# The experts' part added to a stored x1 + z by indexed accumulating transfers, in a fused graph and mixture-of-experts kernel

## What was changed

The graph stage writes x1 + z straight to the output tensor, in rows of 512 bytes, where it wrote rows of 2 KB to scratch. In the expert stage the reload of it goes, together with the wait of the SyncE queue ahead of that reload. VectorE copies the transposed result from PSUM to `fin` where it added the reloaded tile. GpSimd stores a unit by four indexed transfers (128 rows of 512 bytes each) which add `fin` to the rows of the output, in place of one plain store; the row numbers are made once by an iota in the setup, and the loop over the units is written out in GpSimd's program. The first store of each half waits until that half's x1 + z has landed.

```diff
--- before.py
+++ after.py
@@ -43,7 +43,6 @@
     v.s_dram = nc.dram_tensor("s_scratch", (MB, P, 2, MB, P), FP32, kind="Internal").ap()
     v.z_dram = nc.dram_tensor("z_scratch", (U, P, 2, CW), FP32, kind="Internal").ap()
     v.c_dram = nc.dram_tensor("c_scratch", (U, 3 * E, CW), FP32, kind="Internal").ap()
-    v.res_dram = nc.dram_tensor("res_scratch", (U, P, CW), FP32, kind="Internal").ap()
 
     v.x_units = x.rearrange("(h q) (n p) f -> h n p q f", q=Q, p=P)
     v.out_units = out.rearrange("(h q) (n p) f -> h n p q f", q=Q, p=P)
@@ -79,6 +78,7 @@
         v.d_inv = sb("d_inv", [P, MB], FP32)
         v.d_out = sb("d_out", [P, MB], FP32)
         v.deg_neg = sb("deg_neg", [P, MB], FP32)
+        v.row_of = sb("row_of", [P, 2, MB, Q], mybir.dt.int32)
 
 
         cursor[0] = (cursor[0] + 63) // 64 * 64
@@ -178,7 +178,6 @@
         v.b2_parts = sb("b2_parts", [3 * E, P], FP32R, at)
         v.z_e = [sb(f"z_e{i}", [P, 2, CW], FP32R, at) for i in range(2)]
         v.c_parts = [sb(f"c_parts{i}", [3 * E, CW], FP32R, at) for i in range(2)]
-        v.r_e = [sb(f"r_e{i}", [P, CW], FP32, at) for i in range(2)]
         v.o_t = sb("o_t", [P, CW], FP32, at)
         v.fin = [sb(f"fin{i}", [P, CW], FP32, at) for i in range(2)]
         v.c_all = [sb("c_all0", [P, E, CW], FP32, at), sb("c_all1", [P, E, CW], FP32, [stage_at[1]])]
@@ -449,7 +448,7 @@
 
 
 def setup_stage(nc, sem, v):
-    E, MB, CW, Q = v.E, v.MB, v.CW, v.Q
+    E, MB, CW, Q, N = v.E, v.MB, v.CW, v.Q, v.N
     low, up, s_tri, ident = v.low, v.up, v.s_tri, v.ident
 
     low_in = [sem(f"low_in{i}") for i in range(3)]
@@ -461,6 +460,7 @@
     col_added = sem("col_added")
     col_done = sem("col_done")
     zeroed = sem("zeroed")
+    v.rows_made = sem("rows_made")
     deg_step = v.deg_step = sem("deg_step")
     d_ready = v.d_ready = sem("d_ready")
     d_out_made = v.d_out_made = sem("d_out_made")
@@ -527,6 +527,9 @@
         pool.memset(v.col_sum[:, MB - 1, :], 0.0).then_inc(consts_made, 1)
         for e in range(E):
             pool.memset(v.rev_iota[:, :, e:e + 1], float(E - e)).then_inc(consts_made, 1)
+
+        pool.iota(v.row_of[:, :, :, :], pattern=[[Q * N, 2], [P, MB], [N, Q]], base=0,
+                  channel_multiplier=1).then_inc(v.rows_made, 1)
         pool.wait_ge(consts_made, 5 + E)
         pool.affine_select(out=ident[:, :], in_=ident[:, :], compare_op=ALU.not_equal, fill=1.0,
                            base=0, pattern=[[-1, P]], channel_multiplier=1).then_inc(consts_made, 1)
@@ -814,7 +817,7 @@
 
         def store_unit(u):
             sp.wait_ge(res_done, u + 1)
-            sp.dma_start(v.res_dram[unit(u)], v.res[:, :, :].rearrange("p q f -> p (q f)")).then_inc(res_out[half(u)], 16)
+            sp.dma_start(v.out_units[half(u), node_block(u)], v.res[:, :, :]).then_inc(res_out[half(u)], 16)
             sp.wait_ge(z_hi_done, u + 1)
             sp.wait_ge(z_lo_done, u + 1)
             sp.dma_start(v.z_dram[unit(u)], v.z_hl[:, :, :].bitcast(FP32)).then_inc(z_out[half(u)], 16)
@@ -947,7 +950,7 @@
 
         def store_last(u):
             act.wait_ge(res_done, u + 1)
-            act.dma_start(v.res_dram[unit(u)], v.res[:, :, :].rearrange("p q f -> p (q f)")).then_inc(res_out[1], 16)
+            act.dma_start(v.out_units[half(u), node_block(u)], v.res[:, :, :]).then_inc(res_out[1], 16)
             act.wait_ge(z_hi_done, u + 1)
             act.wait_ge(z_lo_done, u + 1)
             act.dma_start(v.z_dram[unit(u)], v.z_hl[:, :, :].bitcast(FP32)).then_inc(z_out[1], 16)
@@ -1148,7 +1151,6 @@
     z_in = [sem(f"z_in{i}") for i in range(2)]
     c_in = [sem(f"c_in{i}") for i in range(2)]
     c_all_in = [sem(f"c_all_in{i}") for i in range(4)]
-    r_in = [sem(f"r_in{i}") for i in range(2)]
     h_done = sem("h_done")
     gelu_done = sem("gelu_done")
     gated_done = sem("gated_done")
@@ -1218,9 +1220,6 @@
             for rows, part in (((0, 2 * E), (E, 3 * E)), ((2 * E, 3 * E), (E, 2 * E))):
                 sp.dma_start(v.c_parts[s][rows[0]:rows[1], :].bitcast(FP32),
                              unit_gates[:, part[0]:part[1], :].rearrange("a e n -> (a e) n")).then_inc(c_in[s], 16)
-            wait(sp, fin_done, u - 1)
-            sp.dma_start(v.r_e[s][:, :],
-                         v.res_dram[bass.ds(u, 1)].rearrange("a p n -> (a p) n")).then_inc(r_in[s], 16)
 
         for stored, count in v.half_stores[0]:
             sp.wait_ge(stored, count)
@@ -1236,17 +1235,24 @@
                 body(h, s, 2 * h + s)
 
     def gpsimd(pool):
-        def store(h, s, u):
-
+        out_rows = v.out.rearrange("b n f -> (b n) f")
+
+        def store(u):
+            s = u % 2
+            if u % MB == 0:
+                res_landed, count = v.half_stores[u // MB][0]
+                pool.wait_ge(res_landed, count)
             pool.wait_ge(fin_done, u + 1)
-            half, n = (0, u) if isinstance(u, int) else (u // MB, u & (MB - 1))
-            rows = v.out_units[bass.ds(half, 1), bass.ds(n, 1)]
-            pool.dma_start(rows.rearrange("a c p q f -> p (a c q) f"),
-                           v.fin[s][:, :].rearrange("p (q f) -> p q f", f=P)).then_inc(stored[s], 16)
-
-        over_units(pool, store)
+            for q in range(Q):
+                pool.indirect_dma_start(out_rows, bass.IndirectOffsetOnAxis(ap=rows[:, u * Q + q:u * Q + q + 1], axis=0),
+                                        v.fin[s][:, q * P:(q + 1) * P], None, compute_op=ALU.add).then_inc(stored[s], 16)
+
+        pool.wait_ge(v.rows_made, 1)
+        rows = v.row_of[:, :, :, :].rearrange("p h n q -> p (h n q)")
+        for u in range(U):
+            store(u)
         for s in range(2):
-            pool.wait_ge(stored[s], 16 * (U // 2))
+            pool.wait_ge(stored[s], 16 * Q * (U // 2))
 
     def tensor(pe):
         def up_product(s, u, e):
@@ -1356,9 +1362,8 @@
         def finish(u, s):
 
             dve.wait_ge(o_turned, u + 1)
-            dve.wait_ge(r_in[s], 8 * u + (16 - 8 * s))
-            wait(dve, stored[s], 8 * u - 8 * s)
-            dve.tensor_tensor(out=v.fin[s][:, :], in0=ps_t[:, :], in1=v.r_e[s][:, :], op=ALU.add).then_inc(fin_done, 1)
+            wait(dve, stored[s], 8 * Q * u - 8 * Q * s)
+            dve.tensor_copy(v.fin[s][:, :], ps_t[:, :]).then_inc(fin_done, 1)
 
         def body(h, s, u):
             known = isinstance(u, int)
```

## What the kernel has to compute

```python
def reference(x, adj, W, router_w, w1, b1, w2, b2):
    # graph layer
    HW = einsum('bnf,fo->bno', layernorm(x), W)
    A = relu((adj + adj.T) * 0.5)
    d = where(A.sum(1) > 0, A.sum(1) ** -0.5, 0)
    L = eye(N) - d[:, None] * A * d[None, :]
    x = x + relu(einsum('nm,bmo->bno', L, HW))         # x1
    # mixture of experts, 8 experts, 2 chosen per token
    z = layernorm(x)
    probs = softmax(z @ router_w.T)
    rw, re = top_k(probs, 2); rw = rw / max(rw.sum(-1), 1e-12)
    combine = zeros(tokens, 8); combine[token, re] = rw
    y = z
    for e in range(8):
        y = y + combine[:, e:e+1] * (gelu(z @ w1[e] + b1[e], exact) @ w2[e] + b2[e])
    return x + y                                       # x1 + z + experts' part
```

## Baseline

| what | value |
|---|---|
| median of 3 runs | 965.71 us (964.76 to 966.42) |
| profiled execution | 967.4 us, span in the trace 965.7 us |
| mean granted TensorE clock | 0.976 of full speed |
| TensorE busy (matmul) | 900.4 us, 93% of the span |
| VectorE busy | 645.8 us, 67% |
| ScalarE busy | 517.5 us, 54% |
| GpSimd busy | 310.2 us, 32% |
| DMA | 222.98 MB, mean 231 GB/s |
| HBM read / written | 157.89 MB / 64.49 MB |

### Profiler output for the unedited kernel

One profiled execution on the slowest core, in us unless ns is written; L12 is line 12 of the kernel. 1 busy time (PEld: TensorE's weight loads), 2 busy tenths in 40 slices (PEclk: granted clock), 3 DMA queues, 4 the chain that ended last, 5 costly groups with the idle time before them and its releaser, 6 DMA issues.

```text
span 965.7 us, 15348 instructions
## 1 busy us (share of the span) xinstructions
PE 900.4 (93%) x4446; PEld 728.1 (75%) x4446; DVE 645.8 (67%) x1558; ACT 517.5 (54%) x899; POOL 310.2 (32%) x312
## 2 busy tenths in 40 slices
PE   4776799999999999999999688999999999999996
PEld 4774588888787888878888566777777777777774
DVE  3987543657877533333424376888888888888886
ACT  3665233243444312122121366888888888888885
POOL 0699234564666544463444400000000000000000
PEclk9997899999999999999999779999999999999999
DMA  9983265585766247866666653777777777777771
GB/s 285 330 239 119 98 240 218 210 293 170 251 219 203 81 158 265 299 254 237 252 233 250 245 194 141 265 265 265 265 265 265 265 265 265 264 264 266 265 265 44
DMA packets 93022, 222.98 MB, mean 231 GB/s; under 512 B 8856, under 2 KB 59568, under 8 KB 81072
## 3 DMA queue, kind: packets, MB, share of 16 engines
q1 hardware_dynamic: 86752, 211.59, 62.2%
q0 software_dynamic: 2560, 8.39, 2.2%
q10 hardware_dynamic: 3664, 2.43, 0.9%
HBM read 157.89 MB, written 64.49 MB: 230 GB/s over the span
## 4 chain that ended last, share of the span: by engine, by line
PE 82%; DVE 6%; POOL 4%; issue 3%; ACT 2%; DMA 2%; DVEq 0%; ACTq 0%; SPq 0%; POOLq 0%
PE bank L906 11%; PE bank L908 11%; PE bank L907 11%; PE bank L1272 7%; PE bank L1259 6%; PE bank L1261 6%; PE bank L1260 6%; PE bank L1274 6%; PE bank L1273 6%; POOL col_sum L543 2%; PE bank L854 2%; PE bank L330 2%; DVE y_lo L699 2%; PE bank L862 2%; PE bank L1280 2%
## 5 line engine op out<-in xcount | busy, mean ns | idle before, releaser
L1348 DVE TENSOR_TENSOR gated<-c_all,act_h 128x512 f32<-128x512 f32 x256 | 177.0, 692 | 63.6 <-ACT act_h L1310 58.5
L1310 ACT ACTIVATE act_h<-bank,b_sb 128x512 f32<-128x512 f32 x256 | 176.6, 690 | 77.8 <-PE bank L1261 74.9
L1353 DVE TENSOR_TENSOR g_lo<-gated,g_hi 128x512 fp32r<-128x512 f32 x256 | 175.5, 685 | 0.1
L1317 ACT ACTIVATE g_hi<-gated 128x512 fp32r<-128x512 f32 x256 | 159.0, 621 | 1.7 <-DVE gated L1348 1.7
L1244 POOL DMA_DIRECT2D out<-fin x32 | 24.3, 761 | 387.2 <-DVE fin L1361 382.1
L906 PE MATMUL bank<-y_hi,stage 128*128 128x512 f32 x256 | 111.7, 436 | 3.7 <-DVE y_lo L699 3.6
L1272 PE MATMUL bank<-g_hi,w_hi 128*128 128x512 f32 x256 | 107.8, 421 | 3.7 <-DVE g_lo L1353 3.6
L1259 PE MATMUL bank<-z_e,w_hi 128*128 128x512 f32 x256 | 105.3, 411 | 5.6 <-DMA z_e<-z_scratch 5.6
L988 POOL TENSOR_TENSOR rstd<-var_eps,neg_half 128x4 f32<-128x4 f32 x32 | 48.5, 1516 | 180.4 <-DVE var_eps L1025 179.9
L906 PE MATMUL bank<-y,stage 128*128 128x512 f32 x256 | 104.5, 408 | 0.0
L993 POOL TENSOR_SCALAR z<-x,mv,rstd 128x128 f32<-128x128 f32 x128 | 101.4, 805 | 3.4
(11 more groups left out here) (118 smaller groups left out, 1588.6 us busy)
## 6 DMA issues: line engine op xcount, KB each, us to landing
c_all<-c_scratch SPq DMA_DIRECT2D x64, 1024.0 KB, 8.0
s_scratch<-stage SPq DMA_DIRECT2D x14, 2048.0 KB, 8.4
stage<-s_scratch SPq DMA_DIRECT2D x14, 2048.0 KB, 8.0
z_e<-z_scratch SPq DMA_DIRECT2D x32, 512.0 KB, 6.9
z_scratch<-z_hl SPq DMA_DIRECT2D x31, 512.0 KB, 2.7
x_raw<-in_x SPq DMA_DIRECT2D x32, 256.0 KB, 7.4
x_res<-in_x SPq DMA_DIRECT2D x32, 256.0 KB, 7.3
r_e<-res_scratch SPq DMA_DIRECT2D x32, 256.0 KB, 2.7
```

The source lines that it names most:

```text
L1310: act.activation(v.act_h[e % R][:, :], ps_h[e % 2][:, :], ACT.Gelu, bias=v.b1_sb[:, e:e + 1]).then_inc(gelu_done, 1)
L1317: act.activation(v.g_hi[e % R][:, :], v.gated[e % R][:, :], ACT.Copy).then_inc(hi_done, 1)
L1348: dve.tensor_tensor(out=v.gated[e % R][:, :], in0=v.c_all[s][:, e, :], in1=v.act_h[e % R][:, :], op=ALU.mult).then_inc(gated_done, 1)
L1353: dve.tensor_tensor(out=v.g_lo[e % R][:, :], in0=v.gated[e % R][:, :], in1=v.g_hi[e % R][:, :].bitcast(FP32), op=ALU.subtract).then_inc(lo ...
```

## A guess before measuring

TensorE was taken to set the expert stage's pace, leaving only the end to change: 4.0 us more for transfers, about 1 us saved at the gap, 0.5 us more landing, +3.5 us on 965.7, giving 969.2 us, range 965.6 to 982.0.

## Measured

New time over old: 1.0089, so slower.

The changed kernel took 973.48 us (median of 7 runs, 971.59 to 978.59), the kernel before 966.42 us (median of 7, 964.76 to 968.96). The medians are 7.1 us apart. The ratio of the executions is 1.0089, with a 95% interval of 1.0071 to 1.0107, which would be 8.6 us (6.9 to 10.3). The profiled spans are 974.0 and 965.7 us, 8.3 us apart. So the change costs some 7 to 9 us, about 1% of the time, and this is clear of the noise.

What follows compares the result with a forecast made beforehand.

Steps and rivals of the forecast that it cites:

- the middle of the expert stage is worth nothing: Expert stage, 620 to 930 us: TensorE busy all 310 us sets the pace; reload and four indexed transfers are off its path.
- the copy in place of the addition shortens a VectorE instruction: VectorE, expert stage: the copy shortens one 0.70 us instruction a unit, but VectorE, busy 271.33 of 310.00 us, is no limit.
- The price of the four transfers at the end: GpSimd after the last fin: four indexed transfers in a row, 1.2 us each, 4.8 us, which is 4.0 us more.
- The queue of the unit before: GpSimd at the end: the forecast counted only the last unit's four transfers and gave no term for the unit before.
- the issue gap of 1.30 us: Between the last fin and GpSimd's transfer: constant addresses in the written-out loop should save about 1 us.
- The landing: End of the span: read, add and write of the last rows may cost 0.5 us more.
- The strongest rival: End: gap vanishes, copy saves 0.2 us, indexed transfer 0.75 us or less; tail grows 0.8 us, 966.4 us; same: 0.30.
- this last rival: Expert stage: 512-byte accumulating rows crowd gates' loads or hold up VectorE, half a microsecond a unit, 982 us; slower overall: 0.63.

## Looking back

### Why the prediction was right in its direction and too small in its size

**The main cause.** The changed kernel is about 7 to 9 us slower (1.0089 times, 1.0071 to 1.0107) because GpSimd issues the last two units as eight indexed, adding transfers, one after the other, each 1.55 us of GpSimd with 0.30 us between them. VectorE's last tile was ready at 960.6 us in both kernels. Before, one transfer of 0.75 us followed it and the span ended at 965.7 us. After, GpSimd was still at work on the unit before until 963.1 us, took 7.1 us for the last unit's four transfers, and the span ended 3.5 us later, at 974.0. With one plain adding transfer in place of the four indexed ones in the last two units alone, and everything else of the change kept, the kernel took 966.27 us, 1.0002 times before (0.9989 to 1.0016). Its trace still has 0.9 us more behind the last tile than before (6.0 against 5.1 us), too little for these times to resolve.

**That the middle of the expert stage is worth nothing: right.** The prediction said that TensorE sets the pace there and that neither the reload that goes nor the transfers that come lie on its path. Before and after, TensorE was busy 310.00 of 310 us at a granted clock of 1.00, and the last tile `fin` started at 959.88 and 959.87 us. GpSimd's time in that window rose ninefold, from 18.80 to 168.36 us, and it cost nothing, since the four transfers of a unit take about 7.5 us there (four times 1.65 and three gaps of 0.30) of the 12.1 us that a unit lasts. The DMA share rose from 0.73 to 0.83, and the gates' loads still landed sooner, in 5.7 us where it had been 8.2. With the 120 indexed transfers of the first 30 units kept and only the last two units plain, nothing of the loss was left that the times resolve.

**That the copy in place of the addition shortens a VectorE instruction: wrong, and of no weight.** The copy from PSUM takes what the addition took (median ns, the lines of the tile view, before and then after):

```profile
L1361 DVE TENSOR_TENSOR fin<-bank,r_e x32: 683/684/692, 587.3 to 959.9; 128x512 f32<-128x512 f32 x32
```
```profile
L1366 DVE COPY fin<-bank x32: 682/684/693, 586.9 to 959.9; 128x512 f32<-128x512 f32 x32
```

**The price of the four transfers at the end: the right mechanism, mis-sized.** The prediction took 1.2 us for each, 4.8 us in all, from the 0.75 us of the plain store. They took 7.1 us: four times 1.55 and three gaps of 0.30. So each instruction was put 0.35 us too low, and the gaps between them at nothing. The row that it went by was of a transfer that neither adds nor is indexed. The runs take the two apart. With the addition left out an indexed transfer took 0.96 us at the end of the span and 1.09 us in the middle of the stage, where one with the addition took 1.55 and 1.57. A plain one with the addition took 1.28 us. So adding costs about 0.5 to 0.6 us for each instruction, and an indexed transfer of 128 rows costs 0.2 to 0.35 us more than a plain one of 512. The heaviest factor is that there are four of them. With 64 rows in place of 128 the instruction still took 1.41 us at the end of the span, 0.14 us less, and 1.57 us in the middle of the stage, no less. The Trainium skill, DMA: Bandwidth & Descriptors, section "Anatomy of one DMA — SWDGE (gpsimd) path", says of generating descriptors that many can be emitted before the incremental cost shows up. By that rule the number of rows should hardly matter, and the 0.14 us at most for 64 rows agree.

**The queue of the unit before: not seen.** The prediction had the last unit's transfers start as soon as its tile was ready, and counted on about 1 us saved from the issue gap of 1.30 us because the addresses are constants. The gap did go. Before, GpSimd began 1.69 us after the last tile; with plain adding transfers in the last two units it was 0.28 us, with them in every unit 0.69 us. That the constants do it was not tested by itself. But in the changed kernel GpSimd could not use it. The last two units' tiles come only 5.1 us apart (954.78 and 959.87 us), while in the steady stage they are 12.1 us apart; the unit before took GpSimd 7.3 us (955.75 to 963.08), so it was still being issued when the last tile was ready. The start came 1.1 us later than before instead of 1 us earlier, 2.1 us off the forecast. With the last unit plain and the one before it indexed the kernel took 969.73 us against 966.27 with both plain, and had 2.5 us more behind its last tile (8.5 against 6.0), which shows this wait by itself.

**The landing: about right.** The prediction allowed 0.5 us more for the rows that are read, added and written; it was 0.8 us (3.5 against 2.7 us behind GpSimd's last instruction). That is for a last transfer of 128 rows. One plain adding transfer of 512 rows needed 4.1 to 4.5 us, 1.4 to 1.8 more than the plain store. That is more than this form saves at the gap (1.0 to 1.4 us).

In sum the prediction had 3.5 us more than before. The transfers came out 2.3 us larger (7.1 less 4.8), the start 2.1 us later, the landing 0.3 us longer: 3.5 and 4.7 are 8.2, and the traces differ by 8.3 us.

**The strongest rival.** That an indexed transfer takes no more than the plain store's 0.75 us and the time stays at 966.4 us did not hold: it took 1.55 us. That the adding rows would crowd the gates' loads or hold up VectorE by half a microsecond a unit did not hold either: these loads landed sooner, and the last tile was ready at the same time as before.

**What was luck.** The measured 973.48 us lies in the stated range of 965.6 to 982.0 us, but the range reached that high only for this last rival, which did not happen. The prediction's own account of the end gave 3.5 us, under half of the 8.3 us between the traces.

### What to carry to other kernels

An engine with idle time in every steady step can still set the end: price new work on it at the last steps, where the tiles come closer together than in the steady state (here 5.1 us instead of 12.1), and add what the step before still has in its queue. For transfers issued by GpSimd count the instructions first and the rows second, and do not take the price of an adding or indexed one from a plain store. Where the rows are regular, as here, one plain adding transfer does the work of four indexed ones: 1.28 us of GpSimd instead of 7.1, and a kernel of 966.54 us instead of 973.48. Work that moves from a path with slack to an idle engine gains nothing in the middle, and what it leaves behind the last matmul is paid in full.

### What the runs showed of the hardware

- Time on GpSimd for one transfer of 128 partitions, at the end of the span: plain store of 512 rows 0.75 us, plain adding one of 512 rows 1.27 to 1.41 us, indexed of 128 rows 0.96 us, indexed and adding of 128 rows 1.55 us, of 64 rows 1.41 us. The medians from 620 to 930 us are 0.75, 1.28, 1.09, 1.57 and 1.57 us. Back to back there are 0.30 us between indexed ones.
- From the end of GpSimd's last instruction to the end of the span: plain store of 512 rows 2.7 us, plain adding one of 512 rows 4.1 to 4.5 us, indexed of 128 rows 3.1 us, indexed and adding of 128 rows 3.5 us. So an addition in HBM by the transfer costs at its issue, 0.5 to 0.6 us, and again at its landing, 0.4 us for 128 rows and 1.4 to 1.8 us for 512.
- For the same 8.4 MB GpSimd's queue had 2560 packets with plain stores, 4096 with indexed ones, 16896 with plain adding and 18432 with indexed adding ones. The queue took 2.2%, 2.3%, 7.2% and 8.0% of the DMA engines' time.
- A copy of 128x512 FP32 from PSUM on VectorE took 684 ns, as the addition with an SBUF tile had.
- A store in rows of 512 bytes to the output landed in 2.3 us, one in rows of 2 KB to scratch in 2.0 us (medians of 31 stores of 256 KB).
